# State-space scan over 16 states, walked channel half by channel half, with decays in PSUM and each scan cut in two

## What was changed

The loop now runs over m = 0 to 31, first all 16 states of half 0, then all 16 of half 1. The spreads of B and C are therefore made once for each half and state, 32 times instead of 16, and so is the copy of C. The decays of one half and state are written to two PSUM banks of 512 tokens, with no second buffer: ScalarE refills a bank once the scan that read it is over. Each scan is made as two scans of 512 tokens, the second beginning with the last element of the first; the next drive is made between the two, and drives have two buffers. p_y holds one half only, so the sum of half 0 (skip term and gate) is made inside the loop, at m = 17 and 18, and after the loop only that of half 1 is left.

```diff
@@ -605,21 +605,22 @@
     BUF, LAG = 3, 1
+    M = 2 * NS
+    FIRST_SUM = NS + 1
     with stage(nc, "ms") as (sb, ps, sem):
         w_d = sb("w_d", [P, 2])
         wo, epst, table = sb("wo", [P, 2, P]), sb("eps", [P, 1]), sb("table", [P, 1])
-        drive = sb("drive", [P, 2, L])
-        decay, c_sb = sb("decay", [P, 2, 2, L]), sb("c_sb", [P, 2, L])
-        hs, hc = sb("hs", [P, 2, BUF, L]), sb("hc", [P, 2, BUF, L])
-        p_b, p_c, p_y = ps("p_b", [P, L]), ps("p_c", [P, L]), ps("p_y", [P, 2, L])
+        drive, c_sb = sb("drive", [P, 2, L]), sb("c_sb", [P, 2, L])
+        hs, hc = sb("hs", [P, BUF, L]), sb("hc", [P, BUF, L])
+        p_b, p_c, p_y, decay = ps("p_b", [P, L]), ps("p_c", [P, L]), ps("p_y", [P, L]), ps("decay", [P, L])
         y, dev, sq, rs = u, drive[:, 0, :], drive[:, 1, :], c_sb[:, 0, :]
         part = c_sb[:, 1, :]
         loaded, eps_set, table_in = sem("loaded"), sem("eps_set"), sem("table_in")
-        b_mm, c_mm, y_mm = sem("b_mm"), sem("c_mm"), sem("y_mm")
+        b_mm, c_mm, y_mm, last_mm = sem("b_mm"), sem("c_mm"), sem("y_mm"), sem("last_mm")
         decay_ready, c_ready = sem("decay_ready"), sem("c_ready")
         drive_ready, h_ready, hc_ready, last_ready = (
             sem(n) for n in ("drive_ready", "h_ready", "hc_ready", "last_ready"))
-        base_ready, y1_ready, out_mm = (sem(n) for n in ("base_ready", "y1_ready", "out_mm"))
+        base_ready, sum_ready, out_mm = (sem(n) for n in ("base_ready", "sum_ready", "out_mm"))
         y_ready = [sem(f"y_ready{h}") for h in range(2)]
         part_ready, x_ready, mean_mm, dev_ready = (sem(n) for n in ("part_ready", "x_ready", "mean_mm", "dev_ready"))
         sq_ready, var_mm, log_ready, rs_ready, xn_ready = (
@@ -636,54 +637,54 @@
             @block.tensor
             def _(pe):
-                def spread(n):
-                    if n > 0:
-                        pe.wait_ge(c_ready, n)
+                def spread_b(m):
+                    if m > 0:
+                        pe.wait_ge(drive_ready, m)
                     for c in range(NC):
-                        mm = pe.matmul(cut(p_c, c), sel[:, 1, n, :], cut(parts, c), start=True, stop=True)
+                        mm = pe.matmul(cut(p_b, c), sel[:, 0, m % NS, :], cut(parts, c), start=True, stop=True)
+                    mm.then_inc(b_mm, 1)
+                def spread_c(m):
+                    if m > 0:
+                        pe.wait_ge(c_ready, m)
+                    for c in range(NC):
+                        mm = pe.matmul(cut(p_c, c), sel[:, 1, m % NS, :], cut(parts, c), start=True, stop=True)
                     mm.then_inc(c_mm, 1)
-                    if n > 0:
-                        pe.wait_ge(drive_ready, 2 * n)
+                def add(m):
+                    pe.wait_ge(hc_ready, m + 1)
+                    if m == NS:
+                        pe.wait_ge(sum_ready, 1)
                     for c in range(NC):
-                        mm = pe.matmul(cut(p_b, c), sel[:, 0, n, :], cut(parts, c), start=True, stop=True)
-                    mm.then_inc(b_mm, 1)
-                def add(n):
-                    for h in range(2):
-                        pe.wait_ge(hc_ready, 2 * n + h + 1)
-                        for c in range(NC):
-                            mm = pe.matmul(p_y[:, h, c * CH:(c + 1) * CH], ident[:, :],
-                                           hc[:, h, n % BUF, c * CH:(c + 1) * CH], start=(n == 0), stop=False,
-                                           skip_group_check=True)
-                        mm.then_inc(y_mm, 1)
+                        mm = pe.matmul(cut(p_y, c), ident[:, :], cut(hc[:, m % BUF, :], c), start=(m % NS == 0),
+                                       stop=False, skip_group_check=True)
+                    mm.then_inc(y_mm, 1)
                 def add_last():
-                    n = NS - 1
                     for c in range(NC):
-                        for h in range(2):
-                            pe.wait_ge(last_ready, 2 * c + h + 1)
-                            pe.matmul(p_y[:, h, c * CH:(c + 1) * CH], ident[:, :],
-                                      hc[:, h, n % BUF, c * CH:(c + 1) * CH], start=False, stop=True,
-                                      skip_group_check=True).then_inc(y_mm, 1)
+                        pe.wait_ge(last_ready, c + 1)
+                        pe.matmul(cut(p_y, c), ident[:, :], cut(hc[:, (M - 1) % BUF, :], c), start=False, stop=True,
+                                  skip_group_check=True).then_inc(last_mm, 1)
                 pe.wait_ge(sel_in, 16)
-                spread(0)
-                for n in range(NS):
-                    if n + 1 < NS:
-                        spread(n + 1)
-                    if n >= LAG:
-                        add(n - LAG)
-                for n in range(NS - LAG, NS - 1):
-                    add(n)
+                spread_b(0)
+                spread_c(0)
+                for m in range(M):
+                    if m + 1 < M:
+                        spread_b(m + 1)
+                        spread_c(m + 1)
+                    if m >= LAG:
+                        add(m - LAG)
+                for m in range(M - LAG, M - 1):
+                    add(m)
                 add_last()
                 pe.wait_ge(loaded, 32)
                 for c in range(NC):
                     for h in range(2):
-                        pe.wait_ge(y_ready[h], c + 1)
+                        pe.wait_ge(y_ready[h], 1 if h == 0 else c + 1)
                         if c == 0 and h == 0:
-                            pe.wait_ge(c_ready, NS)
+                            pe.wait_ge(c_ready, M)
                         mm = pe.matmul(cut(p_c, c), wo[:, h, :], y[:, h, c * CH:(c + 1) * CH],
                                        start=(h == 0), stop=(h == 1))
                     mm.then_inc(out_mm, 1)
@@ -695,21 +696,22 @@
                     pe.wait_ge(sq_ready, c + 1)
                     pe.matmul(cut(p_b, c), average[:, :], cut(sq, c), start=True, stop=True).then_inc(var_mm, 1)
-                pe.wait_ge(y1_ready, 2 * NC)
-                keep_clock(pe, p_y[:, 0, :], average, CLOCK_SCAN)
+                pe.wait_ge(sum_ready, 1 + NC)
+                keep_clock(pe, p_y[:, 0:CH], average, CLOCK_SCAN)
             @block.scalar
             def _(act):
-                for n in range(NS):
-                    for h in range(2):
-                        if n >= 2:
-                            wait_apart(act, h_ready, 2 * (n - 2) + h + 1)
-                        act.activation(decay[:, h, n % 2, :], at(delta, h * L, L), ACT.Exp,
+                for m in range(M):
+                    h, n = divmod(m, NS)
+                    for c in range(NC):
+                        if m > 0:
+                            wait_apart(act, h_ready, NC * (m - 1) + c + 1)
+                        act.activation(cut(decay, c), at(delta, h * L + c * CH, CH), ACT.Exp,
                                        scale=a_neg[:, h, n:n + 1]).then_inc(decay_ready, 1)
-                    act.wait_ge(c_mm, n + 1)
-                    if n >= 2:
-                        act.wait_ge(hc_ready, 2 * (n - 1))
-                    act.activation(c_sb[:, n % 2, :], p_c[:, :], ACT.Copy).then_inc(c_ready, 1)
+                    act.wait_ge(c_mm, m + 1)
+                    if m >= 2:
+                        act.wait_ge(hc_ready, m - 1)
+                    act.activation(c_sb[:, m % 2, :], p_c[:, :], ACT.Copy).then_inc(c_ready, 1)
                 angles.scalar_sine(act)
                 act.wait_ge(eps_set, 1)
@@ -729,62 +731,72 @@
             @block.gpsimd
             def _(pool):
-                pool.tensor_tensor(hc[:, 0, BUF - 1, :], xn[:, :], g[:, :], ALU.mult).then_inc(base_ready, 1)
+                pool.tensor_tensor(hc[:, BUF - 1, :], xn[:, :], g[:, :], ALU.mult).then_inc(base_ready, 1)
                 pool.wait_ge(base_ready, 1)
-                pool.tensor_tensor(x[:, :], x[:, :], hc[:, 0, BUF - 1, :], ALU.add).then_inc(base_ready, 1)
-                for n in range(NS - 1):
-                    for h in range(2):
-                        pool.wait_ge(h_ready, 2 * n + h + 1)
-                        pool.wait_ge(c_ready, n + 1)
-                        if n >= BUF:
-                            pool.wait_ge(y_mm, 2 * (n - BUF) + h + 1)
-                        pool.tensor_tensor(hc[:, h, n % BUF, :], hs[:, h, n % BUF, :], c_sb[:, n % 2, :],
-                                           ALU.mult).then_inc(hc_ready, 1)
-                for c in range(NC):
-                    pool.wait_ge(y1_ready, 2 * c + 2)
-                    pool.tensor_tensor(y[:, 1, c * CH:(c + 1) * CH], y[:, 1, c * CH:(c + 1) * CH],
-                                       at(gate, L + c * CH, CH), ALU.mult).then_inc(y_ready[1], 1)
+                pool.tensor_tensor(x[:, :], x[:, :], hc[:, BUF - 1, :], ALU.add).then_inc(base_ready, 1)
+                for m in range(M - 1):
```

(81 more changed lines are left out.)

## The computation

```python
delta = jax.nn.softplus(x @ Wd1.T @ Wd2_w.T + Wd2_b)
Bm = x @ WB.T
Cm = x @ WC.T
def step(h, inp):
    x_l, d_l, B_l, C_l = inp
    A_bar = jnp.exp(d_l[:, :, None] * A)
    h = A_bar * h + (d_l * x_l)[:, :, None] * B_l[:, None, :]
    y_l = jnp.einsum('ben,bn->be', h, C_l)
    return (h, y_l)
_, ys = jax.lax.scan(step, h0, xs)      # over 1024 tokens
...
y = y + x * W_D
y = y * jax.nn.silu(skip)
y = y @ out_w.T
return resid + y
```

## Baseline

| what | value |
|---|---|
| median of 3 runs | 1230.18 us (1229.06 to 1230.86) |
| the profiled execution's own span, slowest core (core 5) | 1242.4 us |
| spans of the 8 cores in it | 1211.8 to 1242.4 us |
| scans, VectorE, 32 of 128x1024 | 104.2 us busy, mean 3294 ns |
| drives, VectorE, 32 of 128x1024 | 37.2 us busy, mean 1201 ns |
| products by C, GpSimd, 30 of 128x1024 | 98.4 us busy, mean 3299 ns |
| additions by the identity, TensorE, 120 instructions | 75.1 us busy |
| decays, ScalarE, 32 of 128x1024 | 36.5 us busy, mean 1147 ns |
| spreads of B and of C, TensorE, 32 each of 512 columns | 13.2 and 12.1 us busy |

### One profiled run, no edit

The page is one execution under the profiler, slowest core; times in us unless marked ns, Lnnn a source line. Parts: engine busy times, 40 slices in busy tenths (PEclk is TensorE's granted clock), DMA queues, the critical chain, the costliest instruction groups (busy, mean ns, idle before and its releaser), DMA issues. The chain is left out here.

```text
span 1242.4 us, 12350 instructions; the slowest of 8 cores (1211.8 to 1242.4 us)
## 1 busy us (share of the span) xinstructions
PE 1057.0 (85%) x4002; PEld 430.0 (35%) x4002; DVE 733.9 (59%) x1122; ACT 494.3 (40%) x831; POOL 295.5 (24%) x409
## 2 busy tenths in 40 slices
PE   7685777689899999999998357999999676799995
PEld 4231222256334344434445112333332142344432
DVE  4688999957333333333333645888897174566633
ACT  5255343240322433343334014666666541144451
POOL 2246777550000000000000012233232010443421
PEclk9776777888888899999998556999999977899997
DMA  4301000030510000000002780000000056500000
GB/s 118 70 0 27 0 0 1 0 120 1 181 60 1 1 1 0 1 1 0 1 1 67 147 174 9 5 6 6 6 5 7 10 142 147 216 1 6 6 5 15
DMA packets 20840, 48.56 MB, mean 39 GB/s; under 512 B 8481, under 2 KB 11162, under 8 KB 18402
## 3 DMA queue, kind: packets, MB, share of 16 engines
q1 hardware_dynamic: 19240, 47.62, 14.6%
q0 software_dynamic: 1536, 0.16, 0.1%
HBM read 42.87 MB, written 3.16 MB: 37 GB/s over the span
## 5 line engine op out<-in xcount | busy, mean ns | idle before, releaser
L2391 DVE TENSOR_REDUCE a_mx<-a_ring 128x1 f32<-128x512 f32 x352 | 218.7, 660 | 73.7 <-PE a_ring L2297 58.0
L2357 ACT ACTIVATE a_prob<-a_score 128x512 f32<-128x512 f32 (+3 forms) x384 | 184.6, 546 | 121.4 <-PE a_score L2314 81.3
L1363 DVE TENSOR_TENSOR f_hid<-f_pw,f_sg 128x512 f32<-128x512 f32 x160 | 106.9, 689 | 208.6 <-PE f_pw L1211 106.4
L1304 ACT ACTIVATE f_sg<-f_pg 128x512 f32<-128x512 f32 x162 | 96.2, 597 | 200.8 <-PE f_pg L1251 200.7
L2297 PE MATMUL a_ring<-e_kst,e_qst 72*128 72x512 bf16 x352 | 139.1, 407 | 32.3 <-DMA e_qst<-scratch2q 18.7
L2314 PE MATMUL a_score<-e_qst,e_kst 75*128 75x512 bf16 (+3 forms) x384 | 133.2, 362 | 26.4 <-DMA e_qst<-a_mrow 21.0
L1220 PE MATMUL f_acc<-f_hid,f_late 128*128 128x512 f32 x216 | 115.2, 617 | 0.2 <-DVE f_hid L1363 0.2
L1251 PE MATMUL f_pg<-xn,f_late 128*128 128x512 f32 x216 | 113.1, 606 | 1.9 <-ACT f_sg L1304 1.9
L741 POOL TENSOR_TENSOR ms_hc<-ms_hs,ms_c_sb 128x1024 f32<-128x1024 f32 x30 | 98.4, 3299 | 33.4 <-DVE ms_hs L763 33.4
L763 DVE TENSOR_TENSOR_SCAN ms_hs<-ms_decay,ms_drive 128x1024 f32<-128x1024 f32 x32 | 104.2, 3294 | 0.0
L1853 POOL MEMSET vst<- 128x2048 f32 x2 | 3.6, 1804 | 418.0 <-POOLq L64 418.0
(11 more groups left out here) (355 smaller groups left out, 1345.0 us busy)
## 6 DMA issues: line engine op xcount, KB each, us to landing
e_w<-in_e_w SPq DMA_DIRECT2D x10, 768.0 KB, 10.4
f_late<-in_e_w SPq DMA_DIRECT2D x6, 1152.0 KB, 15.4
wide<-table SPq DMA_DIRECT2D x24, 256.0 KB, 14.4
e_early<-in_e_w SPq DMA_DIRECT2D x3, 1152.0 KB, 13.5
e_kst<-scratch2k SPq DMA_DIRECT2D x36, 64.0 KB
e_qst<-scratch2q SPq DMA_DIRECT2D x12, 192.0 KB
e_kst<-scratch3k SPq DMA_DIRECT2D x36, 64.0 KB
wide<-table SPq DMA_DIRECT2D x16, 128.0 KB, 3.6
```

Source lines behind the costliest of these rows:

```text
L1304: act.activation(sg[:, k % BUF, :], pg[:, k % 2, :], ACT.Silu).then_inc(sg_ready, 1)
L1363: dve.tensor_tensor(hid[:, k % BUF, :], pw[:, r % QUAD, :], sg[:, k % BUF, :], ALU.mult).then_inc(hid_ready, 1)
L2357: act.activation(prob[:, g % 2, hh, lows[g]:CH], score[:, n % NSC, 0:CH - lows[g]], ACT.Exp, scale=scale).then_inc(prob_ready, 1)
L2391: dve.tensor_reduce(mx[:, hh, qt, half:half + 1], slot[:, 0:k1 - k0], AX.X, ALU.max).then_inc(ring.emptied, 1)
```

## Expected

VectorE, always busy, was taken as the bound before, then TensorE and the p_b ring at 3.9 us per half and state. Gains of 16 in the loop, 3 tail, 1 start, less 1.3 for the sum, about 19: 1211 us, range 1197 to 1229.

## On the chip

Change in run time: -1.6%.

| what | before | after |
|---|---|---|
| median | 1229.58 us (6 runs) | 1212.12 us (6 runs) |
| ratio, disturbed runs left out | | 0.9838, 95% interval 0.9812 to 0.9864 |
| stage, first drive to first norm product, median of 8 cores | 155.5 us | 137.9 us |
| of it, first drive to the end of the last scan (the loop) | 139.0 us | 124.4 us |
| of it, from there to the first norm product (the tail) | 16.5 us | 13.5 us |

The stage is 17.6 us shorter in the trace, 14.6 in the loop and 3.0 in the tail, so the difference is made there.

A forecast was written before the change was run, and what follows sets the result against it.

The forecast's parts named there:

- a scan with both inputs in SBUF and GpSimd's product exclude each other: Loop, VectorE beside GpSimd: one waits for the other, scan 2.26 up to 4.45 us; decay in PSUM ends it.
- its rival: Loop: exclusion stays despite decay in PSUM, 4.65 us per turn, 149 us, ending near 1236 us; chance of slower 0.09.
- 1.3 for the sum: Loop: the sum of half 0, now made inside it, costs 1.3 us.
- The chain through product, addition, spread of B, drive and scan piece: Loop: single p_b closes a ring over two halves, about 7.9 us, so 3.9 for each.
- TensorE's speed: Loop, TensorE: spreads 0.7 to 1.0 us each, add 2.0 to 2.6, so 3.4 to 4.6 at granted clock 0.80.
- The forecast's step: Loop: one half and state takes 3.9 us, 32 times 125 against 141 us, a gain of 16.
- two pieces of a scan at 1.15 us each: Loop, VectorE: each scan is cut into two pieces of about 1.15 us.
- the 3.5 forecast: Loop, VectorE: drive 1.16 and two pieces need some 3.5 us for a half and state instead of 4.4.
- 3 us off the tail: Tail after the loop: half of the products and sums remain, 3 us less.
- 1 us at the start: Beginning of the stage: one drive less before the first scan, 1 us less.

## Review

### Why the prediction was right, and where its terms were off

The stage is timed from its first drive to its first norm product, and the loop from the first drive to the end of the last scan, as medians of the 8 cores.

- **The main cause: scans and GpSimd's products stopped taking turns.** The forecast said that a scan with both inputs in SBUF and GpSimd's product exclude each other, and that the decay in PSUM would end it. That is what happened. Before, a scan took 2.26 us alone and up to 4.45 beside a product, and the product 2.33 and up to 4.26. After, the two pieces of a scan never took more than 1.22 and 1.28 us and the product never more than 2.36. In the new order with cut scans, moving the decays from SBUF to PSUM and nothing else took the stage from 165.3 to 137.9 us; with whole scans it went from 164.5 to 141.9, though there the decays also lost their second buffer and were refilled by halves. The old kernel with GpSimd's products left out had scans of 2.27 us in the median with both inputs in SBUF, and its loop took 106.6 us instead of 139.0; its one long scan, of 2.75 us, was beside another GpSimd instruction with two SBUF inputs. The Trainium skill, page "SBUF — State Buffer", section "Who interferes with whom", has the rule: a VectorE instruction with two SBUF inputs contends with a GpSimd instruction that reads SBUF, since its second input comes through the read interface that the two share under an exclusive lock; one with at most one SBUF input, outside the 2-port performance modes, does not. The trace agrees: a scan that had to wait ended 2.15 us after the product ahead of it, almost its whole 2.26, and with one input in PSUM no scan waited for a product.
- **The order alone costs time.** The forecast had no term for it; its rival, 149 us for the loop if the exclusion stays, did. With the new order and the decays left in SBUF the loop measured 150.2 us against 139.0, and the stage 9.0 us more. Both orders take turns, but in the old one two scans ran after each other and then two products, and the first product was already issued while the second scan ran: 4.39 us for a half and state. In the new one each product needs the scan just ahead of it and ends 2.43 us after it, 4.86 for two (in the old order two ended 4.44 us after their scans), and the next scan waits for it: 4.57 us. The sum of half 0 adds 2.6 us to its step, 1.27 of them its own time. The order is what frees the place all the same: p_y held 2 x 1024 tokens in PSUM before and holds 1024 now, and the decays take the other 1024.
- **The size of the loop's gain was right, by terms that were not.** Forecast were 3.9 us for a half and state, 125 us, and 1.3 for the sum, 126 in all, from 141; measured were 124.4 from 139.0. The chain through product, addition, spread of B, drive and scan piece was there, but took 7.36 us for two halves and not 7.9. The term that was off was TensorE's speed. The forecast took its times at the granted clock of 0.80 that the profile before showed; core 1 was granted 0.89 and then 1.00, so an addition took 1.98 us instead of 2.3 and a spread of B 0.60 instead of 0.8. (The lower ends of the forecast's ranges for them, 2.0 and 0.7 us, do occur in the kernel before, but not in the rows that it names.) The profile itself misled here: that execution was granted 0.81 already from 52 to 64 us, ahead of the stage and in code that the change leaves alone, on all 8 cores, where the changed kernel had 1.00 on core 1 and 0.87 or more on the others. So the lower clock was at least in part that execution's and not the old kernel's. Whether the new loop also brings a higher clock is open: from 100 to 200 us the changed kernel was granted 0.91 to 0.96 and the new order with its decays left in SBUF 0.84 to 0.91. The forecast's step was 0.2 us too long, 7 us in all, and on core 1 some 5 us that it left out made up for most of that: 1.4 where TensorE was slow near the start, 0.9 more at the sum, and 6.5 instead of 3.9 us from the last drive to the end of the last scan. That the sizes met is in part luck.
- **That chain, not TensorE's amount of work, held most of what was left.** TensorE, which works in order, spread the B that the next drive needs only after an addition that waited for GpSimd. With the addition moved one step later in TensorE's program VectorE's idle time before the drives fell from 10.2 to 4.9 us and the stage from 137.9 to 134.0 us.
- **The cut.** The forecast took the two pieces of a scan at 1.15 us each; they take 1.20 and 1.27, 2.47 together, where a whole scan with its decay in PSUM takes 2.29. That is 0.18 x 32 = 5.8 us more work, paid back by the refill that it hides: with whole scans VectorE waited 14.2 us for decays and the stage took 4.0 us more. By starts, the pieces and the drive need 3.42 us for a half and state, against the 3.5 forecast.
- **The ends.** I expected 3 us off the tail, the stretch from the last scan to the first norm product, and 3.0 came (16.5 to 13.5); I expected 1 us at the start, where the time from first drive to first scan fell from 2.3 to 1.5 us. The sum of half 0 itself took 1.27 us against 1.3.
- **In total** the forecast was 19 us, to 1211; the medians differ by 17.5 us (1212.12), the ratio of 0.9838 makes it 19.9, and the stage shows 17.6. The forecast put 0.87 on faster and 0.04 on the same. The ratio's interval, 0.9812 to 0.9864, lies wholly below 1: the kernel is faster, by less than 2%.

### What to carry to other kernels

When VectorE and GpSimd instructions of one kind show two durations, one about as long as both engines' work together, count the SBUF inputs on VectorE's side before rearranging anything: one input moved to PSUM took 27 us off a stage here, and the reordering without it made it 9 us longer. Where they must exclude each other, let the next engine's instruction be issued while the other's still runs, as two scans and then two products did here (4.39 us for a half and state against 4.57 with each product behind its own scan). In an engine that works in order, the place of an instruction in its program can close a chain of waits: put what releases the critical engine ahead of what waits for a slow one. And before TensorE's work is priced from a profile, compare the granted clock ahead of the change with that of other executions: the same addition took 3.21 us in a stretch granted 0.50, 2.3 where 0.81 was granted, and 1.98 in one granted 1.00.

### What the runs showed of the hardware that I had not expected

- A wait for the other engine's turn is not shown as idle time but as a longer instruction. VectorE was "busy" for 68.00 of 68.00 us in a stretch of the kernel before, and about 1.03 us of each scan (3.29 in the mean against 2.26 alone), 33 us in 32 scans, was waiting.
- Who pays depends on who comes first. In the new order with whole scans and the decays in SBUF all products took 2.34 to 2.36 us and most scans 3.38; with cut scans and the decays in SBUF most first pieces took 1.19 and all products 3.17 or more; in the kernel before, scans and products were lengthened in turn.
- A scan piece that begins from the last element of the piece before takes 1273 ns, one that begins from a constant 1197, for the same 512 tokens. An input in PSUM costs a whole scan 23 ns (2290 against 2267 in the median, of two different runs), and the exponential of 512 tokens takes 691 ns into PSUM and 723 into SBUF.
- TensorE's clock fell after a short rest. In the kernel whose additions came one step later a rest of 3.86 us, in a stretch granted 1.00, was followed by an addition of 3.28 us, where the one before the rest took 1.88, and by 4 us with a granted clock of 0.57, mostly at 1.2 GHz; the 4 us after that were granted 1.00 again. That the rest brought the lower clock is read from their order in time; no run varied it.
